# Norm constants and mean times power moved from VectorE to GpSimd in a small language tower on one core

## The chip, the core and the metric

The kernel runs on one core of a Trainium2 chip. A core has TensorE (PE: matrix products; PEld is its loading of weights), VectorE (DVE), ScalarE (ACT), GpSimd (POOL) and SyncE (SP, which issues the DMAs here). Each engine works through its own list of instructions in order and waits on semaphores where it needs another engine's result. SBUF is the on-chip memory, PSUM holds the results of matrix products. The metric is the device time of one execution, in microseconds; the median of a few runs is compared.

## What is computed

A token embedding with positions, one layer of attention with a feature map in place of the softmax (linear attention), a hidden layer with gelu, and a gated product with integers of eight bits in place of the activations and weights. The input has 16 rows of 256 tokens; the width D is 256. What matters for the change are the four layer norms, each over the 256 numbers of a token:

```python
def _layernorm(x, axis=-1, eps=1e-05):                  # norm 1 (before attention) and norm 4 (before the gated product)
    m = jnp.mean(x, axis=axis, keepdims=True)
    v = jnp.var(x, axis=axis, keepdims=True)
    return (x - m) / jnp.sqrt(v + eps)
...
    def _layernorm(x, gamma, beta):                     # norm 2 (after attention) and norm 3 (after the hidden layer)
        return (x - mu) * jax.lax.rsqrt(var + EPS_LN) * gamma + beta
...
    h = _L0_tok_ref(x, ...)
    h = h + _L0_attn_ref(_layernorm(h), ...)
    h = h + _L0_ffn_ref(_layernorm(h), ...)
```

## The kernel before

A row of 256 tokens is two tiles of 128 tokens (NT = 2), so a norm's statistics of a row are 128 x 2 numbers. The kernel is written engine by engine, with every wait and signal by hand. There are four stages: constants and weights (to about 36 us), attention (an iteration t for each row, 20 in all), hidden layer (again 20), gated and last product.

An iteration of a stage works on several rows at once. In attention's iteration t, row t is embedded and gets its first norm, row t - 1 its keys, queries and values, row t - 2 its features and the product of keys and values, row t - 3 its attention and output product, row t - 4 its second norm. Iterations 4 to 15 have all of them. The order within an iteration is fixed by the code of each engine, in `attention_pe`, `attention_act`, `attention_dve` and `attention_pool`; in the hidden stage by `hidden_dve`, `hidden_pool` and so on. `both_layers` strings the iterations together, the last attention ones being mixed with the first hidden ones.

A norm runs in steps. DVE takes the statistics (bn_stats, then bn_aggr into `mv`: mean and variance), adds epsilon (`veps`, lines 1163, 1209, 1278 and 1287), POOL raises to the power -1/2 (`power`, line 1452, into `rstd`), DVE makes `nmr` = -mean x power (lines 1204, 1218, 1294, 1299), and the normalisation is value x rstd + nmr: on ACT for norm 1 (line 822), on POOL for norm 2 (line 1473), on DVE for norms 3 and 4 (lines 1305, 1311). Norm n signals `agn`, `vepsn`, `rstdn` and `nmrn` in turn.

The other lines that are spoken of: on PE, line 465 turns the normalised row, line 486 makes the features of the keys, 531 those of the queries, 566 the product of keys and values (kv), and line 414 is a helper for all products in three parts (high x high, high x low, low x high), the output product of an iteration being its last. On DVE, line 1121 bounds the features, 1114 compares the tokens of the next row with the table's rows, 1223 makes the low half of aT (the attention result turned, which the output product needs), 1232 the low half of some query features, 1247 a low half of the hidden layer, 1320 another. On ACT, line 748 takes the exponential for the keys, 762 makes the high half of the query features. On POOL, line 1467 adds the output bias to the residual, 1476 and 1513 multiply by gamma, 1484 and 1515 add beta, 1490 and 1493 subtract for the low half of the query features.

Of the kernel before, what the change touches and what calls it, by code (L numbers as in the profile page):

```python
# [28 lines left out]
def language_tower(nc, x, table, lev_emb, prec_emb, scale_w, freq_adj, comb_w, proj, wqkvT, woT, b_out,  # L29
# [24 lines left out]
    with ExitStack() as ctx:  # L54
# [111 lines left out]
        mhalf = sb("mhalf", [P, NT], F32)  # L166

# [780 lines left out]
        def _(dve):  # L948
# [82 lines left out]
            link(dve.memset(mhalf[:, :], -0.5))  # L1031
            dve.wait_ge(sem("tab_hi"), 1)
# [90 lines left out]
            def attention_dve(t, u, part=ALL):  # L1123
# [36 lines left out]
                s = t - 4  # L1160
                if live(s, B) and part in (ALL, "first"):
                    after(dve, "ag2", s + 1)
                    TS(veps[:, 1, :], mv[:, 1, :, 1], EPS_LN, None, ALU.add).then_inc(sem("veps2"), 1)
# [36 lines left out]
                s = t - 4  # L1200
                if live(s, B) and part in (ALL, "first"):
                    after(dve, "rstd2", s + 1)
                    after(dve, "yn", NT * s)
                    STT(out=nmr[:, 1, :], in0=mv[:, 1, :, 0], scalar=-1.0, in1=rstd[:, 1, :], op0=ALU.mult, op1=ALU.mult
                        ).then_inc(sem("nmr2"), 1)
                s = t
                if live(s, B):
                    after(dve, "ag1", s + 1)
                    TS(veps[:, 0, :], mv[:, 0, :, 1], EPS_LN, None, ALU.add).then_inc(sem("veps1"), 1)  # L1209
# [4 lines left out]
                s = t  # L1214
                if live(s, B):
# [22 lines left out]
            def hidden_dve(t, u, part=ALL):  # L1238
# [53 lines left out]
                if live(s, B):  # L1292
                    after(dve, "rstd3", s + 1)
                    STT(out=nmr[:, 0, :], in0=mv[:, 0, :, 0], scalar=-1.0, in1=rstd[:, 0, :], op0=ALU.mult, op1=ALU.mult
                        ).then_inc(sem("nmr3"), 1)
                s = t - 4
                if live(s, B):
                    after(dve, "rstd4", s + 1)
                    STT(out=nmr[:, 1, :], in0=mv[:, 1, :, 0], scalar=-1.0, in1=rstd[:, 1, :], op0=ALU.mult, op1=ALU.mult
                        ).then_inc(sem("nmr4"), 1)  # L1300
                s = t - 3
                if live(s, B):
                    after(dve, "nmr3", s + 1)
                    for k in range(NT):
                        TS(y2[:, k, :], y2[:, k, :], rstd[:, 0, k:k + 1], nmr[:, 0, k:k + 1], ALU.mult, ALU.add
                           ).then_inc(sem("y2n"), 1)
                s = t - 4
                if live(s, B):
                    after(dve, "nmr4", s + 1)
                    for k in range(NT):  # L1310
                        TS(x_all[:, ds(s * (NT * D) + k * D, D)], h_all[:, ds(s * (NT * D) + k * D, D)],  # L1311
                           rstd[:, 1, k:k + 1], nmr[:, 1, k:k + 1], ALU.mult, ALU.add).then_inc(sem("x3"), 1)
# [124 lines left out]
        def _(pool):  # L1437
# [11 lines left out]

            def power(n, s):  # L1450
# [4 lines left out]
            def attention_pool(t, u, part=ALL):  # L1455
# [4 lines left out]
                if live(s, B):  # L1460
                    after(pool, "yn", NT * s)
                    power(2, s)
# [123 lines left out]
```

## Time and profile before

| | us |
|---|---|
| median of 3 runs (592.59 to 594.16) | 594.12 |
| the profiled execution, its own time | 593.93 |
| its span, first to last instruction | 592.1 |
| TensorE busy | 475.5 (80%) |
| VectorE busy | 501.1 (85%) |
| ScalarE busy | 379.1 (64%) |
| GpSimd busy | 280.5 (47%) |

The rows come from this one profiled execution; times are microseconds from the span's start. A busy share is an average over stages that have different limits, so windows of a single stage are read, then who waits for whom in it. The chain of waits is the work that ended last, followed back from release to release. Instructions that follow each other on an engine overlap a little: the next one's start can stand before the end of the one ahead of it.

### The profile page before, as it was taken

Reading aid. Unit: us, or ns where it says so; the run is one execution under the profiler, and the core shown is the slowest. Engines: PE = TensorE matmul, PEld = TensorE weight load, DVE = VectorE, ACT = ScalarE, POOL = GpSimd, SP = SyncE. Lnnn points to the kernel's source line nnn. Section 1 sums busy time; section 2 is a strip of 40 time slices with the busy share of each in tenths; the row PEclk is TensorE's granted clock in tenths of the full one; section 3 lists DMA queues with packets and bytes.
Section 4 is the critical chain, followed back from the end, with each engine's and each line's share of the span. In section 5 each row is a group of like instructions: output and inputs, shape, how many; then the busy total and the mean of one; then the engine's idle time right before and its main releaser. Section 6 shows DMA issues by size and latency. Waiting matters only on the chain.

```text
span 592.1 us, 15533 instructions
## 1 busy us (share of the span) xinstructions
PE 475.5 (80%) x5927; PEld 377.5 (64%) x5932; DVE 501.1 (85%) x1083; ACT 379.1 (64%) x573; POOL 280.5 (47%) x247
## 2 busy tenths in 40 slices
PE   0056998888888888878998999999999247785786
PEld 0045787777777777767887988888988123332343
DVE  8747799999999999886668999999998839999697
ACT  1617887777777777775644657654643447774992
POOL 2001356666666666677375665676665412220000
PEclk9978999999999999997999999999999669999599
DMA  5250100000000100000032000000100000000134
GB/s 138 66 177 19 20 20 21 23 20 22 20 20 19 48 7 2 3 11 25 4 113 99 19 19 24 32 19 20 37 1 2 0 0 2 0 0 0 37 106 142
DMA packets 17456, 20.08 MB, mean 34 GB/s; under 512 B 2389, under 2 KB 14466, under 8 KB 17410
## 3 DMA queue, kind: packets, MB, share of 16 engines
q1 hardware_dynamic: 17410, 19.46, 10.3%
q8 instruction: 30, 0.49, 0.3%
q14 instruction: 16, 0.13, 0.1%
HBM read 11.05 MB, written 4.21 MB: 26 GB/s over the span
## 4 chain that ended last, share of the span: by engine, by line
PE 27%; issue 25%; DVE 24%; POOL 10%; ACT 9%; SPq 2%; DMA 2%; DVEq 1%; POOLq 0%; ACTq 0%
PE bank L414 17%; POOL rstd L1452 4%; POOL work L1473 2%; DVE work L1121 2%; ACT work L748 2%; SPq L323 2%; PE bank L486 2%; DVE x_all L1311 2%; PE bank L696 2%; DVE stats L1175 2%; DVE work L1223 1%; POOL hid_w L1531 1%; DMA work<-x_all 1%; PE bank L465 1%; DVE stats L1273 1%
## 5 line engine op out<-in xcount | busy, mean ns | idle before, releaser
L1452 POOL TENSOR_TENSOR rstd<-veps,mhalf 128x2 f32<-128x2 f32 x64 | 53.2, 840 | 95.2 <-DVE veps L1209 55.3
L858 ACT ACTIVATE work<-bank,b_c 128x256 f32<-128x256 f32 x128 | 52.5, 469 | 65.6 <-PE bank L414 65.6
L1121 DVE SCALAR_TENSOR_TENSOR work<-work,bank 128x1024 f32<-128x1024 f32 x64 | 76.5, 1216 | 16.4 <-ACT work L756 14.4
L414 PE MATMUL bank<-work,hid_w 128*128 128x256 f16 x768 | 86.5, 273 | 2.9 <-DVE work L1320 2.0
L414 PE MATMUL bank<-hid_w,work 128*128 128x256 f16 x768 | 86.3, 273 | 0.0
L414 PEld LDWEIGHTS bank<-work,hid_w 128*128 128x128 f16 x768 | 74.7, 98 | 12.8 <-DVE work L1320 3.2
L414 PEld LDWEIGHTS bank<-hid_w,work 128*128 128x128 f16 x768 | 75.1, 98 | 8.6
L756 ACT ACTIVATE work<-bank,cols 128x1024 f32<-128x1024 f32 x32 | 33.9, 1111 | 32.0 <-PE bank L531 32.0
L414 PE MATMUL bank<-work,wqkv_hl 128*128 128x256 f16 x384 | 49.6, 282 | 4.7 <-DVE work L1142 4.7
L414 PEld LDWEIGHTS bank<-work,wqkv_hl 128*128 128x128 f16 x384 | 37.4, 101 | 15.3 <-DVE work L1142 5.1
L1493 POOL TENSOR_TENSOR work<-work 128x1024 f16<-128x1024 f32 x16 | 34.1, 2130 | 26.7 <-ACT work L762 26.7
L1247 DVE TENSOR_TENSOR work<-work 128x1024 f16<-128x1024 f32 x32 | 40.3, 1260 | 6.0 <-ACT work L863 5.9
L696 PE MATMUL bank<-wdT,x_all 128*128 128x256 bf16 (+1 forms) x192 | 32.4, 311 | 12.1 <-DVE x_all L1402 7.1
L920 ACT ACTIVATE wqkv_hl<-bank,gscale 128x512 f32<-128x512 f32 (+1 forms) x48 | 30.9, 652 | 16.3 <-PE bank L678 15.2
L414 PE MATMUL bank<-wo_hl,work 128*128 128x256 f16 x192 | 23.6, 272 | 18.4 <-DVE work L1223 18.4
L1375 DVE SCALAR_TENSOR_TENSOR work<-bank,gscale,wqkv_hl 128x512 f32 (+3 forms) x48 | 33.8, 706 | 5.0 <-ACT wqkv_hl L920 5.0
L678 PE MATMUL bank<-hid_w,wgT 128*128 128x512 bf16 (+1 forms) x110 | 27.7, 361 | 12.6 <-DVE work L1375 10.9
L748 ACT ACTIVATE work<-bank,cols 128x1024 f32<-128x1024 f32 x32 | 33.9, 1111 | 4.7 <-PE bank L486 4.7
L497 PE MATMUL bank<-tab_hl,work 128*128 128x256 f16 x128 | 21.1, 292 | 17.5 <-DVE work L1114 17.5
L696 PEld LDWEIGHTS bank<-wdT,x_all 128*128 128x128 bf16 (+1 forms) x192 | 17.7, 106 | 26.9 <-issue 17.3
L1515 POOL TENSOR_TENSOR work<-work,beta_r 128x512 f32<-128x512 f32 x16 | 34.2, 2135 | 1.3
L762 ACT ACTIVATE work<-work 128x1024 f16<-128x1024 f32 x32 | 34.1, 1066 | 0.7 <-DVE work L1121 0.7
(214 smaller groups left out, 1146.6 us busy)
## 6 DMA issues: line engine op xcount, KB each, us to landing
work<-x_all SPq DMA_DIRECT2D x16, 256.0 KB, 2.4
out_h<-x_all SPq DMA_DIRECT2D x7, 512.0 KB, 2.9
tokb<-in_x SPq DMA_DIRECT2D x16, 128.0 KB
tokb<-in_x SPq DMA_DIRECT2D x16, 122.0 KB
x_all<-in_w1T SPq DMA_DIRECT2D x1, 1024.0 KB, 4.9
x_all<-in_w2T SPq DMA_DIRECT2D x1, 1024.0 KB, 7.4
h_all<-in_wqkvT SPq DMA_DIRECT2D x1, 768.0 KB, 7.6
work<-in_w_down SPq DMA_DIRECT2D x1, 704.0 KB, 7.1
```

What stands on the lines that cost most here:

```text
L414: mm = pe.matmul(dst, lhs[a], rhs[b], start=first and n == 0, stop=last and n == 2)
L696: return pe.matmul(bank2[u][:, k * D:(k + 1) * D], lhs, rhs, start=start, stop=stop)
L748: A(kfeat[u][k].rearrange("p a n -> p (a n)"), bank2[k][:, :], ACT.Exp, bias=cols[:, 5:6]).then_inc(sem("kexp"), 1)
L756: A(feat[2 + k].rearrange("p a n -> p (a n)"), bank2[k][:, :], ACT.Exp, bias=cols[:, 5:6]).then_inc(sem("qexp"), 1)
L762: A(qf[0][:, 4 * k:4 * k + 4, :], feat[2 + k], ACT.Copy).then_inc(sem("qf_hi"), 1)
L858: A(hid[k][:, g, :], bank2[k][:, g * S:(g + 1) * S], ACT.Gelu, scale=1.0 / WEIGHT_UP, bias=b1_c[:, c:c + 1]).then_inc(sem("gelu"), 1)
L1121: STT(out=f, in0=f, scalar=1.0, in1=bank2[k][:, :], op0=ALU.min, op1=ALU.max).then_inc(sem(name), 1)
L1247: TT(hid_hl[w][1][:, 4 * k:4 * k + 4, :], hid[k], hid_hl[w][0][:, 4 * k:4 * k + 4, :], ALU.subtract).then_inc(sem("hid_lo"), 1)
L1375: STT(out=work[:, ds(s * PW + i * BT, n)], in0=gated_banks(i)[1][:, 0:n], scalar=gscale[:, 1, i:i + 1], in1=silu[:, i % SILUS, 0:n], op0=A ...
L1452: pool.tensor_tensor(rstd[:, (n - 1) % 2, :], veps[:, (n - 1) % 2, :], mhalf[:, :], ALU.pow).then_inc(sem(f"rstd{n}"), 1)
L1493: pool.tensor_tensor(qf[1][:, 4:8, :], feat[3], qf[0][:, 4:8, :], ALU.subtract).then_inc(sem("qf_lo1"), 1)
L1515: pool.tensor_tensor(h1[w], h1[w], rows(beta_r[:, :]), ALU.add).then_inc(sem("h1_beta"), 1)
```

## The change

For norms 1 and 2, POOL now adds epsilon (a tensor-tensor with a constant tile `eps_ln`) in a new function `deviation`, which then calls `power`; for norm 1 it also makes nmr, one column at a time. For norms 2, 3 and 4 there is no nmr any more: the normalisation subtracts the mean and multiplies with the power. For norms 3 and 4 epsilon stays on DVE. On POOL, norm 1's `deviation` now stands behind the second norm's normalisation and ahead of its product with gamma; `power` stood behind that product. DVE's bn_aggr of norms 1 and 2 gets a wait for the last reader of the previous row's statistics.

```diff
@@ setup, on DVE
+            link(dve.memset(eps_ln[:, :], EPS_LN))
@@ attention_dve
                     after(dve, "bn2", s + 1)
+                    after(dve, "x2_mul", s)
                     for k in range(NT):
                         ins = dve.bn_aggr(mv[:, 1, k, :], stats[:, 1, k, :])
...
-                    after(dve, "ag2", s + 1)
-                    TS(veps[:, 1, :], mv[:, 1, :, 1], EPS_LN, None, ALU.add).then_inc(sem("veps2"), 1)
...
                     after(dve, "bn1", s + 1)
+                    after(dve, "nmr1", s)
...
-                    after(dve, "rstd2", s + 1)
-                    after(dve, "yn", NT * s)
-                    STT(out=nmr[:, 1, :], in0=mv[:, 1, :, 0], scalar=-1.0, in1=rstd[:, 1, :], op0=ALU.mult, op1=ALU.mult
-                        ).then_inc(sem("nmr2"), 1)
...
-                    TS(veps[:, 0, :], mv[:, 0, :, 1], EPS_LN, None, ALU.add).then_inc(sem("veps1"), 1)
...
-                    after(dve, "rstd1", s + 1)
-                    after(dve, "x1", NT * s)
-                    STT(out=nmr[:, 0, :], in0=mv[:, 0, :, 0], scalar=-1.0, in1=rstd[:, 0, :], op0=ALU.mult, op1=ALU.mult
-                        ).then_inc(sem("nmr1"), 1)
@@ hidden_dve (norm 4 likewise, into x_all)
                     after(dve, "rstd3", s + 1)
-                    STT(out=nmr[:, 0, :], in0=mv[:, 0, :, 0], scalar=-1.0, in1=rstd[:, 0, :], op0=ALU.mult, op1=ALU.mult
-                        ).then_inc(sem("nmr3"), 1)
...
-                        TS(y2[:, k, :], y2[:, k, :], rstd[:, 0, k:k + 1], nmr[:, 0, k:k + 1], ALU.mult, ALU.add
+                        TS(y2[:, k, :], y2[:, k, :], mv[:, 0, k, 0:1], rstd[:, 0, k:k + 1], ALU.subtract, ALU.mult
@@ gpsimd
+            def deviation(n, s):
+                i = n - 1
+                after(pool, f"ag{n}", s + 1)
+                pool.tensor_tensor(veps[:, i, :], mv[:, i, :, 1], eps_ln[:, :], ALU.add).then_inc(sem(f"veps{n}"), 1)
+                power(n, s)
+                if n == 1:
+                    pool.wait_ge(sem("setup_done"), 1)
+                    after(pool, "rstd1", s + 1)
+                    for k in range(NT):
+                        ins = pool.tensor_scalar(nmr[:, 0, k:k + 1], mv[:, 0, k, 0:1], rstd[:, 0, k:k + 1], -1.0, ALU.mult,
+                                                 ALU.mult)
+                    ins.then_inc(sem("nmr1"), 1)
@@ attention_pool
                     after(pool, "yn", NT * s)
-                    power(2, s)
+                    deviation(2, s)
...
-                    after(pool, "nmr2", s + 1)
+                    after(pool, "rstd2", s + 1)
...
-                        pool.tensor_scalar(y[:, k, :], y[:, k, :], rstd[:, 1, k:k + 1], nmr[:, 1, k:k + 1],
-                                           ALU.mult, ALU.add).then_inc(sem("yn"), 1)
+                        pool.tensor_scalar(y[:, k, :], y[:, k, :], mv[:, 1, k, 0:1], rstd[:, 1, k:k + 1],
+                                           ALU.subtract, ALU.mult).then_inc(sem("yn"), 1)
+                s = t
+                if live(s, B):
+                    after(pool, "x1", NT * s)
+                    deviation(1, s)
+                s = t - 4
+                if live(s, B):
                     after(pool, "yn", NT * s + NT)
                     pool.tensor_tensor(y, y, rows(gamma_r[:, :]), ALU.mult).then_inc(sem("x2_mul"), 1)
-                s = t
-                if live(s, B):
-                    after(pool, "x1", NT * s)
-                    power(1, s)
```

What follows are instructions in the order in which they stand on an engine; line numbers of the changed kernel are its own, and work stands for many buffers. First POOL in the attention loop, before:

```order
L1452 TENSOR_TENSOR rstd<-veps,mhalf 128x2
L68 ISA
L1467 TENSOR_TENSOR work<-work,bout_r 128x512
L1473 TENSOR_SCALAR work<-work,rstd,nmr 128x256 x2
L68 REGISTER_ALU
L1476 TENSOR_TENSOR work<-work,gamma_r 128x512
L68 REGISTER_ALU x2
L1452 TENSOR_TENSOR rstd<-veps,mhalf 128x2
L1484 ISA
L1484 TENSOR_TENSOR x_all<-work,beta_r 128x512
```

POOL at the same place now:

```order
L1428 TENSOR_TENSOR veps<-mv,eps_ln 128x2
L1440 TENSOR_TENSOR rstd<-veps,mhalf 128x2
L68 ISA
L1455 TENSOR_TENSOR work<-work,bout_r 128x512
L1461 TENSOR_SCALAR work<-work,mv,rstd 128x256 x2
L68 REGISTER_ALU x2
L1428 TENSOR_TENSOR veps<-mv,eps_ln 128x2
L1440 TENSOR_TENSOR rstd<-veps,mhalf 128x2
L1434 TENSOR_SCALAR nmr<-mv,rstd 128x1 x2
L68 REGISTER_ALU
L1470 TENSOR_TENSOR work<-work,gamma_r 128x512
L1474 ISA
```

The first norm's power stood between gamma and beta; with its epsilon and two nmr products it now stands ahead of gamma, and beta (line 1474) follows gamma directly.

DVE in the attention loop, from the first norm's statistics to the low half of aT, before:

```order
L1191 BN_AGGR mv<-stats 128x2 x2
L1198 TENSOR_TENSOR work<-bank,zinv 128x256 x2
L1204 SCALAR_TENSOR_TENSOR nmr<-mv,rstd 128x2
L1209 TENSOR_SCALAR veps<-mv 128x2
L1121 SCALAR_TENSOR_TENSOR work<-work,bank 128x1024
L68 ISA
L1114 TENSOR_SCALAR work<-tokb,cols 128x256 x2
L68 REGISTER_ALU
L1218 SCALAR_TENSOR_TENSOR nmr<-mv,rstd 128x2
L1223 TENSOR_TENSOR work<-bank,work 128x512
```

and now:

```order
L1191 BN_AGGR mv<-stats 128x2 x2
L1198 TENSOR_TENSOR work<-bank,zinv 128x256 x2
L1123 SCALAR_TENSOR_TENSOR work<-work,bank 128x1024
L68 ISA
L1116 TENSOR_SCALAR work<-tokb,cols 128x256 x2
L1207 TENSOR_TENSOR work<-bank,work 128x512
```

Three instructions on norms are gone between the statistics and the low half of aT (line 1207 now), the last of them a wait for POOL's power.

DVE in the hidden stage, around the normalisations of norms 3 and 4, before:

```order
L1278 TENSOR_SCALAR veps<-mv 128x2
L1284 BN_AGGR mv<-stats 128x2 x2
L1287 TENSOR_SCALAR veps<-mv 128x2
L1247 TENSOR_TENSOR work<-work 128x1024
L1294 SCALAR_TENSOR_TENSOR nmr<-mv,rstd 128x2
L1299 SCALAR_TENSOR_TENSOR nmr<-mv,rstd 128x2
L1305 TENSOR_SCALAR work<-work,rstd,nmr 128x256 x2
L1311 TENSOR_SCALAR x_all<-h_all,rstd,nmr 128x256 x2
```

and now:

```order
L1262 TENSOR_SCALAR veps<-mv 128x2
L1268 BN_AGGR mv<-stats 128x2 x2
L1271 TENSOR_SCALAR veps<-mv 128x2
L1231 TENSOR_TENSOR work<-work 128x1024
L1279 TENSOR_SCALAR work<-work,mv,rstd 128x256 x2
L1285 TENSOR_SCALAR x_all<-h_all,mv,rstd 128x256 x2
```

Both nmr products are gone, and norm 3's normalisation follows the hidden layer's low half directly, with a wait for norm 3's power alone.

## Rows read from the trace of the kernel before

**Rows 1.** Windows: busy time (and instructions) by engine, granted TensorE clock, DMA.

```profile
core 0: us, PE busy (x) PEld busy (x) DVE busy (x) ACT busy (x) POOL busy (x), PEclk, DMA share, GB/s
90.40:247.27 156.87, 139.99 (x2618) 120.24 (x2619) 141.29 (x329) 120.81 (x188) 104.75 (x100) 1.00 0.06 19
389.00:454.40 65.40, 65.26 (x598) 58.73 (x599) 60.26 (x138) 34.38 (x65) 42.27 (x31) 1.00 0.05 17
```

**Rows 2.** List of waits: who waits for whom: us in total, times, longest.

```profile
POOL work L1473 <- DVE nmr L1204: 34.9, 16, 2.6
...
PE bank L414 <- DVE work L1223: 18.4, 13, 1.6
...
PE bank L414 <- DVE work L1320: 2.0, 3, 0.9
```

**Rows 3.** Chain of waits in one attention iteration: start, us, what.

```profile
201.80 0.76 POOL rstd L1452
...
203.73 0.69 DVE work L1223
```

**Rows 4.** Timeline of DVE there: start, us, instruction, [idle before <- releaser].

```profile
198.31 0.18 DVE L1191 BATCH_NORM_AGGREGATE mv<-stats 128x2 f32<-128x6 f32 x2
...
201.16 1.10 DVE L1114 TENSOR_SCALAR work<-tokb,cols 128x256 f16<-128x256 int32 x2
202.68 1.13 DVE L1218 SCALAR_TENSOR_TENSOR nmr<-mv,rstd 128x2 f32<-128x2 f32 x1 [0.42 <-POOL rstd L1452]
```

**Rows 5.** Timeline of POOL in the same iteration.

```profile
192.54 2.13 POOL L1493 TENSOR_TENSOR work<-work 128x1024 f16<-128x1024 f32 x1 [1.86 <-ACT work L762]
...
195.58 1.29 POOL L1467 TENSOR_TENSOR work<-work,bout_r 128x512 f32<-128x512 f32 x1
199.39 1.10 POOL L1473 TENSOR_SCALAR work<-work,rstd,nmr 128x256 f32<-128x256 f32 x2 [2.52 <-DVE nmr L1204]
200.57 1.28 POOL L1476 TENSOR_TENSOR work<-work,gamma_r 128x512 f32<-128x512 f32 x1
...
202.52 1.27 POOL L1484 TENSOR_TENSOR x_all<-work,beta_r 128x512 f32 x1
203.75 1.16 POOL L1490 TENSOR_TENSOR work<-work 128x512 f16<-128x512 f32 x1
```

**Rows 6.** Timeline of PE: iteration 3's output product, then kv and output product here.

```profile
75.93 1.48 PE L414 MATMUL bank<-wo_hl,work 128*128 128x256 f16 x12
...
202.02 1.10 PE L566 MATMUL bank<-work 128*32 128x64 f32 x64
204.56 0.71 PE L414 MATMUL bank<-wo_hl,work 128*128 128x256 f16 x5 [1.43 <-DVE work L1223]
```

**Rows 7.** Timeline of ACT in the same iteration.

```profile
193.76 2.12 ACT L748 ACTIVATE work<-bank,cols 128x1024 f32<-128x1024 f32 x2 [0.32 <-PE bank L486]
...
201.84 1.08 ACT L762 ACTIVATE work<-work 128x1024 f16<-128x1024 f32 x1
203.89 1.09 ACT L822 ACTIVATE work<-h_all,nmr,rstd 128x256 f32 x2 [0.98 <-issue]
```

**Rows 8.** Two lines on POOL over the span: ns min/median/max.

```profile
L1452 POOL TENSOR_TENSOR rstd<-veps,mhalf x64: 690/706/1771, 36.5 to 472.2; 128x2 f32<-128x2 f32 x64
...
L1445 POOL MEMSET work<- x6: 152/338/498, 1.4 to 3.4; 128x32 f32 x2, 128x480 f32 x2, 128x272 f16 x2
```

**Rows 9.** Timeline of DVE in one hidden iteration.

```profile
384.27 0.15 DVE L1294 SCALAR_TENSOR_TENSOR nmr<-mv,rstd 128x2 f32<-128x2 f32 x1
...
385.01 0.73 DVE L1305 TENSOR_SCALAR work<-work,rstd,nmr 128x256 f32<-128x256 f32 x2
...
387.27 1.21 DVE L1247 TENSOR_TENSOR work<-work 128x1024 f16<-128x1024 f32 x1
```

**Rows 10.** Timeline of POOL in that hidden iteration.

```profile
387.28 2.34 POOL L1515 TENSOR_TENSOR work<-work,beta_r 128x512 f32<-128x512 f32 x1
```

**Rows 11.** Timeline of POOL after TensorE's last hidden product.

```profile
467.27 1.36 POOL L1513 TENSOR_TENSOR work<-work,gamma_r 128x512 f32<-128x512 f32 x1 [0.92 <-DVE work L1305]
```

**Rows 12.** Timeline of DVE in the first attention iteration.

```profile
36.13 0.17 DVE L1209 TENSOR_SCALAR veps<-mv 128x2 f32<-128x2 f32 x1
```

More of the change, by code:

```diff
@@ L166, in language_tower @@
         mhalf = sb("mhalf", [P, NT], F32)
+        eps_ln = sb("eps_ln", [P, NT], F32)
         psum = [ctx.enter_context(nc.psum_tensor(f"bank{i}", [P, 1024 if i < 4 else 512], F32)) for i in
@@ L1159, in attention_dve @@
                     ins.then_inc(sem("kv_lo"), 1)
-                s = t - 4
-                if live(s, B) and part in (ALL, "first"):
-                    after(dve, "ag2", s + 1)
-                    TS(veps[:, 1, :], mv[:, 1, :, 1], EPS_LN, None, ALU.add).then_inc(sem("veps2"), 1)
                 s = t - 2
@@ L1199, in attention_dve @@
                            zinv[:, k, :].unsqueeze(2).to_broadcast([P, H, HD]), ALU.mult).then_inc(sem("an"), 1)
-                s = t - 4
-                if live(s, B) and part in (ALL, "first"):
-                    after(dve, "rstd2", s + 1)
-                    after(dve, "yn", NT * s)
-                    STT(out=nmr[:, 1, :], in0=mv[:, 1, :, 0], scalar=-1.0, in1=rstd[:, 1, :], op0=ALU.mult, op1=ALU.mult
-                        ).then_inc(sem("nmr2"), 1)
-                s = t
-                if live(s, B):
-                    after(dve, "ag1", s + 1)
-                    TS(veps[:, 0, :], mv[:, 0, :, 1], EPS_LN, None, ALU.add).then_inc(sem("veps1"), 1)
                 s = t - 2
@@ L1298, in hidden_dve @@
                     after(dve, "rstd4", s + 1)
[L1299 to L1304, printed above, removed]
-                        TS(y2[:, k, :], y2[:, k, :], rstd[:, 0, k:k + 1], nmr[:, 0, k:k + 1], ALU.mult, ALU.add
[L1306 to L1309, printed above, removed]
                     for k in range(NT):
                         TS(x_all[:, ds(s * (NT * D) + k * D, D)], h_all[:, ds(s * (NT * D) + k * D, D)],
-                           rstd[:, 1, k:k + 1], nmr[:, 1, k:k + 1], ALU.mult, ALU.add).then_inc(sem("x3"), 1)
+                           mv[:, 1, k, 0:1], rstd[:, 1, k:k + 1], ALU.subtract, ALU.mult).then_inc(sem("x3"), 1)
                 s = t - 1
@@ L1448, in _ @@
             pool.wait_ge(sem("setup_done"), 1)
+            def deviation(n, s):
[6 more added lines that the diff above has]
+                    after(pool, "rstd1", s + 1)
+                    for k in range(NT):
+                        ins = pool.tensor_scalar(nmr[:, 0, k:k + 1], mv[:, 0, k, 0:1], rstd[:, 0, k:k + 1], -1.0, ALU.mult,
+                                                 ALU.mult)
+                    ins.then_inc(sem("nmr1"), 1)
             def power(n, s):
@@ L1470, in attention_pool @@
                     pool.wait_ge(sem("setup_done"), 1)
-                    after(pool, "nmr2", s + 1)
+                    after(pool, "rstd2", s + 1)
                     for k in range(NT):
-                        pool.tensor_scalar(y[:, k, :], y[:, k, :], rstd[:, 1, k:k + 1], nmr[:, 1, k:k + 1],
-                                           ALU.mult, ALU.add).then_inc(sem("yn"), 1)
-                    after(pool, "yn", NT * s + NT)
-                    pool.tensor_tensor(y, y, rows(gamma_r[:, :]), ALU.mult).then_inc(sem("x2_mul"), 1)
+                        pool.tensor_scalar(y[:, k, :], y[:, k, :], mv[:, 1, k, 0:1], rstd[:, 1, k:k + 1],
+                                           ALU.subtract, ALU.mult).then_inc(sem("yn"), 1)
                 s = t
@@ L1479, in attention_pool @@
                     after(pool, "x1", NT * s)
-                    power(1, s)
+                    deviation(1, s)
+                s = t - 4
+                if live(s, B):
+                    after(pool, "yn", NT * s + NT)
+                    pool.tensor_tensor(y, y, rows(gamma_r[:, :]), ALU.mult).then_inc(sem("x2_mul"), 1)
                 s = t - 4
```

3 lines of the change are left out of this document (1 added, 2 removed).

## The prediction

> **What bounds the kernel now.** I read the stage windows first. Between 90.40 and 247.27 us, eleven iterations of the attention loop (14.26 us each), TensorE is busy for 139.99 of 156.87 us; in the later hidden stage it is busy for 65.26 of 65.40 us, so it alone bounds that one. In both its granted clock is 1.00 [rows 1]. So the question for the attention loop is what TensorE's missing microseconds wait for. The list of waits answers it: 18.4 us in 13 waits of the output product for DVE L1223, the low half of aT; POOL waits 34.9 us in 16 waits for DVE L1204, the second norm's mean times power; in the hidden stage TensorE waits only 2.0 us in 3 waits, for DVE L1320 [rows 2]. The chain of waits through one iteration shows why L1223 is late: it runs through POOL's normalisation and product with gamma to the first norm's power at 201.80, and only then to L1223 at 203.73 [rows 3].
>
> Follow that iteration on the engines. POOL has its second power and the residual (L1467) done at 196.87, then stands idle for 2.52 us until DVE reaches nmr L1204 at the end of its queue [rows 5]. Then come normalisation (1.10), gamma (1.28), and behind them the first norm's power. On DVE the first norm's statistics were ready at 198.49 (L1191), yet nmr L1218 can start only at 202.68, and its two elements take 1.13 us [rows 4]: it ends at 203.81, with POOL's beta product L1484, which ran from 202.52 to 203.79 [rows 5]. In the same way the compare pair L1114 takes 1.10 us while gamma runs until 201.85 [rows 4, 5]. So large POOL products hold DVE's small instructions up. L1223 stands behind all this; TensorE finished kv (L566) at 203.12 and waits 1.43 us for it [rows 6]. The iteration just before POOL's norm work begins is a natural test: there the output product starts at 75.93, with no wait named [rows 6].
>
> **Attention loop, twelve full iterations.** On DVE the change removes both epsilon additions and both nmr products (about 0.16 each, and 1.13 for the held one), on POOL it adds one epsilon addition for each norm and two one-element nmr products for the first. Prices of these four: no row shows one. Below stands the shortest memset on POOL, 152 ns, above it the power on two elements, median 706 ns [rows 8]. The two subtractions of 512 and 1024 elements, 1.16 and 2.13 us [rows 5], give a line that meets zero elements at about 0.18, so I take 0.2 for an addition; for an nmr product I take 0.3, between the memset and the 0.55 of one normalising tensor-scalar (1.10 for two). Hand-overs on POOL are 0.08 (200.49 to 200.57), from DVE to POOL 0.18 (199.21 to 199.39).
>
> New layout on the same clock. POOL's L1493 ends at 194.67 and may come 0.3 later, since ACT's copies move (below). Epsilon 0.2, power 0.71, residual 1.29 and normalisation 1.10 with hand-overs end near 198.4; nothing waits for DVE there any more. The first norm's statistics are ready at 198.49; epsilon ends at 198.87, power (0.75) at 199.70, the two nmr at 200.38. ACT asks for nmr only when its query copy (L762 from 201.84) is done, at about 202.8, so the normalised row comes from 202.82 instead of 203.89 [rows 7]. Even at 0.7 for each of the four, POOL would be ready at about 202.2. Gamma now runs 200.38 to 201.66. DVE issues the compare at 201.16, is held until gamma ends, and finishes the pair 0.41 later, as before (201.85 to 202.26): 202.07. L1223 (0.68) then ends near 202.7, and 0.14 later, at 202.84, the output product could start. TensorE is busy with kv until 203.12, so its own queue is the next thing late: the 1.43 us go, with 0.3 us to spare. ACT starts the row 0.31 ahead of the output product instead of 0.67 ahead; the 0.36 eats the 0.32 it idles before the key exponentials [rows 7], and I leave 0.05 per iteration for it. POOL's queue stays covered: 104.75 us in eleven iterations is 9.5 each [rows 1], and 1.0 more still fits into 12.8. What is queued behind the moved power on POOL (gamma, beta, the two subtractions) comes about a microsecond later than it could, and TensorE asks for those subtractions only in the next iteration's product. Sum: 12 x (1.43 - 0.05) = 16.6 us. Bounds: 18.4 (every wait) above, 9 below (rival one at its middle price).
>
> **Hidden stage and tail.** Here DVE loses nmr L1294 and L1299, so normalisation L1305 starts at 384.27, right behind L1247, instead of 385.01 [rows 9], 0.74 earlier, because it needs only the third norm's power. TensorE's waits for DVE here are three, of at most 0.9 and 2.0 us in all [rows 2]; two iterations of 0.74 close the longest, so I take 1.9 (bounds 0 and 2.0). After TensorE's last work the same 0.74 shows openly: POOL idles 0.92 for L1305 ahead of gamma at 467.27 [rows 11], and so one iteration earlier. I take 1.5 for the tail, last nmr included (bounds 0.3 and 1.9). Later iterations are full of TensorE work: nothing.
>
> A port question decides whether L1305 really starts then: the second power (L1452) is still running. In the attention loop the compare pair ended at 202.26, inside a power that ran 201.80 to 202.56 [rows 3, 4], so a power does not hold DVE off for its length. The Trainium skill (SBUF — State Buffer, Who interferes with whom) says that the pair of ports which DVE and GpSimd share is held for a whole instruction, the other engine blocking fully. By that rule L1305 would gain only 0.1 an iteration here and less in the tail, and the sum would be some 2 us higher, about 576.5. The row above speaks against it for so short a POOL instruction, and I go by the row.
>
> **Startup.** In the first iteration the norm lies open on the path: epsilon 0.17 at 36.13 [rows 12] and nmr 0.15 become 0.2 and 0.6, with another hand-over: +0.5 (bounds 0 and +1.5 with all at the memset's or the power's price). The last row's second norm saves an nmr and pays a POOL epsilon: 0 (bounds ±0.3). The memset of the epsilon constants stands ahead of a wait for ACT: 0.
>
> Sum: 593.93 (the profiled run; 0.19 under the median of 594.12) - 16.6 - 1.9 - 1.5 + 0.5 = 574.4.
>
> **Rivals.** One: the compare is caught by the beta product too. Beta now follows gamma directly. If POOL gets the port between the two halves of the compare, DVE waits for 1.27 more: the output product starts at 203.6 to 203.9 instead of 203.13, 0.47 to 0.76 lost in each of twelve iterations, 5.6 to 9.1, so 580 to 583.5. For it: L1218 was held by exactly this product. Against it: in the hidden stage DVE's L1247 issues at 387.27 behind a held instruction, POOL's beta at 387.28, and it is beta that stretches, to 2.34 us from 1.27 [rows 9, 10, 5]. It decides itself by about 0.01 us, and a cheap nmr (under about 0.18) would let gamma end before the compare and put beta ahead of its second half.
>
> Two: in the hidden stage the second power is delayed by L1305, which now follows L1247 without a gap; then L1311 and gamma come late, the 1.9 and about 1 of the tail are lost: 577.3. Against it the same rows 3 and 4.
>
> Three, slower: POOL becomes the bound. 9.5 us of work, four small instructions at a price p and about 1.0 of hand-overs exceed today's 14.26 if p is over 0.93. At 1.1 that is 0.7 an iteration over twelve: about 602. Against it: the dearest small row, the power, has a median of 0.706, and its longest, 1.771, was one held up [rows 8].
>
> Four: the waits close only by half, because a wait hidden right behind L1223 (kv's operands, ACT's chain) takes over: 593.93 - 9 = about 585. Rows 6 at 75.93 speak against it.
>
> **How the numbers follow.** Forecast (572 to 576.5) 0.60, rival one 0.18, rival two 0.11, rival four 0.07, rival three 0.04. The predicted time is the forecast's 574.4. The range begins at 571.5 (593.93 less 18.4, 2.0 and 1.9) and ends at 582, which takes in rival two and most of rival one; left out are rivals three and four, the upper end of one and some chance of a still larger gain, about 0.2. A measurement of this kernel can tell about 0.3%, 1.8 us. Faster 0.95; same 0.02 and slower 0.03 share rival three.
>
> **What would show it.** In the profile after: the attention loop's period near 12.85; no TensorE wait for the low half of aT; POOL's normalisation without its 2.52 us of idle time; the first norm's nmr on POOL ending two microseconds before ACT's row; the compare pair still near 0.9 to 1.1 us (over 2 would be rival one); POOL's one-element instructions under 0.7 us; L1305 directly behind L1247. The forecast is wrong if DVE or ACT waits newly appear between kv and the output product, or if the period stays above 13.3.

## The result and the profile after

The changed kernel took 587.7 us (median; 587.1 to 589.3) where the kernel before took 594.1 (592.6 to 596.9) on the same chip: a ratio of 0.989, interval [0.985, 0.993]. The forecast was 574.4, its range 571.5 to 582. So it is faster, as forecast, but by 1.1%, a third of the forecast gain, and the time lies above the range. A profiled run of 588.11 us is read against the one of before.

Cut at starts of TensorE's products, the two spans compare like this. Attention goes from the first output product to the thirteenth (twelve periods), hidden from the third row's down product (the second of the hidden layer's two) to the fifteenth's (twelve more), the tail from there to the product that turns the maxima (L651 before, L652 after).

| us | before | after | difference | forecast |
|---|---|---|---|---|
| startup, to the first output product | 75.93 | 77.84 | +1.91 | +0.5 |
| attention, twelve periods | 171.34 | 156.29 | -15.05 | -16.6 |
| between the two loops | 68.31 | 69.52 | +1.21 | 0 |
| hidden, twelve periods | 133.39 | 139.57 | +6.18 | -1.9 |
| tail | 26.28 | 26.49 | +0.21 | -1.5 |
| rest | 116.84 | 116.59 | -0.25 | 0 |
| span | 592.1 | 586.3 | -5.8 | -19.5 |

So the gain came in attention, and the hidden stage gave 6.2 us back. The windows of the two stages and of the late hidden iterations, in the columns of [rows 1]:

```profile
core 0: us, PE busy (x) PEld busy (x) DVE busy (x) ACT busy (x) POOL busy (x), PEclk, DMA share, GB/s
91.06:234.13 143.07, 140.11 (x2619) 120.66 (x2619) 133.97 (x285) 118.81 (x187) 129.04 (x144) 1.00 0.07 21
303.64:443.22 139.58, 133.97 (x1199) 117.56 (x1196) 132.52 (x259) 75.32 (x143) 72.74 (x60) 0.99 0.06 20
368.00:434.00 66.00, 63.15 (x571) 55.43 (x570) 64.24 (x129) 35.65 (x67) 34.50 (x29) 1.00 0.06 21
```

In attention TensorE does the same 140 us of work in 143 instead of 157. In the late hidden iterations, where it was busy for 65.26 of 65.40 us [rows 1], it now stands still for some 4%, and VectorE is the busier one, with 64.24 of 66.00. VectorE has less to do than before (259 instructions in twelve periods, 280 before) and yet is busy 10 us longer (132.52; 122.84 before). The list of waits, against [rows 2]:

```profile
PE bank L415 <- DVE work L1294: 6.4, 11, 1.4
PE bank L415 <- DVE work L1207: 3.5, 12, 0.7
```

L1207 (L1223 before) is the low half of aT: 18.4 us of waiting are down to 3.5. L1294 (L1320 before) is the low half of x2T in the hidden stage: 2.0 have become 6.4.

One attention iteration of the changed kernel on POOL, then on VectorE (against [rows 4, 5]):

```profile
201.95 2.43 POOL L1461 TENSOR_SCALAR work<-work,mv,rstd 128x256 f32<-128x256 f32 x2
204.34 0.20 POOL L1428 TENSOR_TENSOR veps<-mv,eps_ln 128x2 f32<-128x2 f32 x1
204.62 0.71 POOL L1440 TENSOR_TENSOR rstd<-veps,mhalf 128x2 f32<-128x2 f32 x1
205.51 0.49 POOL L1434 TENSOR_SCALAR nmr<-mv,rstd 128x1 f32<-128x1 f32 x2 [0.18 <-POOL rstd L1440]
205.96 1.27 POOL L1470 TENSOR_TENSOR work<-work,gamma_r 128x512 f32<-128x512 f32 x1
207.41 1.38 POOL L1474 TENSOR_TENSOR x_all<-work,beta_r 128x512 f32 x1 [0.18 <-POOL work L1470]
```

```profile
206.13 1.52 DVE L1116 TENSOR_SCALAR work<-tokb,cols 128x256 f16<-128x256 int32 x2
207.57 0.68 DVE L1207 TENSOR_TENSOR work<-bank,work 128x512 f16<-128x512 f32 x1
```

POOL no longer waits for VectorE. Its small instructions cost what was assumed (0.20 for an epsilon, about 0.26 for one nmr). But the pair of normalisations takes 2.43 instead of 1.10 [rows 5], and everything behind it is that much later: gamma begins at 205.96 and holds the compare pair, and L1207 still holds TensorE up, by 0.2 to 0.3 us in most iterations.

And one hidden iteration, on VectorE and on POOL (against [rows 9, 10]):

```profile
375.35 1.22 DVE L1231 TENSOR_TENSOR work<-work 128x1024 f16<-128x1024 f32 x1
376.49 0.73 DVE L1279 TENSOR_SCALAR work<-work,mv,rstd 128x256 f32<-128x256 f32 x2
377.29 2.78 DVE L1285 TENSOR_SCALAR x_all<-h_all,mv,rstd 128x256 f32<-128x256 f32 x2
379.99 1.21 DVE L1231 TENSOR_TENSOR work<-work 128x1024 f16<-128x1024 f32 x1
```

```profile
375.03 2.23 POOL L1440 TENSOR_TENSOR rstd<-veps,mhalf 128x2 f32<-128x2 f32 x2 [3.08 <-DVE veps L1262]
377.30 1.27 POOL L1503 TENSOR_TENSOR work<-work,gamma_r 128x512 f32<-128x512 f32 x1
378.65 1.27 POOL L1505 TENSOR_TENSOR work<-work,beta_r 128x512 f32<-128x512 f32 x1
```

L1279 (norm 3, L1305 before) does start right behind L1231, as forecast. But the second of the two powers ends only at 377.26, at the end of L1279; norm 4's normalisation L1285 (L1311 before) waits for it, and starts in the same hundredth as gamma. Its first half then takes as long as gamma, its second as long as beta: 2.78 us for two instructions of 0.40 each. So it goes in ten of the twelve periods; in the other two the first half runs unheld. From L1279's start to the next low half (L1231) it is 3.50 us; from the first nmr product to L1247 it was 3.00 [rows 9]. In the kernel before, norm 4's pair started 0.17 us ahead of gamma, and only its second half was held:

```profile
385.66 1.69 DVE L1311 TENSOR_SCALAR x_all<-h_all,rstd,nmr 128x256 f32<-128x256 f32 x2
```

```profile
385.83 1.37 POOL L1513 TENSOR_TENSOR work<-work,gamma_r 128x512 f32<-128x512 f32 x1 [0.92 <-DVE work L1305]
```

### The profile page after: what moved, and what is told of

The parts are those of the page before. It is cut to its first block, busy times and chain, and to the rows that moved or that the text cites. A ratio compares the mean times of both kernels' runs of the same rounds, so it can differ in the third digit from the quotient of the medians.

```text
span 586.3 us, 15493 instructions
## 1 busy us (share of the span) xinstructions
PE 480.4 (82%) x5932; PEld 379.1 (65%) x5932; DVE 500.0 (85%) x988; ACT 377.4 (64%) x573; POOL 306.0 (52%) x311
## 4 chain that ended last, share of the span: by engine, by line
issue 19%; DVE 16%; POOL 7%; PE 6%; ACT 1%; DMA 1%; SPq 1%; DVEq 0%; POOLq 0%
PE bank L415 5%; POOL rstd L1440 4%; DVE x_all L1285 4%; DVE stats L1257 2%; DVE stats L1238 1%; POOL hid_w L1521 1%; DVE work L1306 1%; DVE x_all L1390 1%; DVE work L1294 1%; DVE amax L1299 1%; DMA work<-x_all 1%; PE bank L697 1%; DVE x_all L1380 1%; SPq L324 1%; ACT x_all L933 1%
## 5 line engine op out<-in xcount | busy, mean ns | idle before, releaser
L415 PE MATMUL bank<-hid_w,work 128*128 128x256 f16 x768 | 88.0, 276 | 0.0
L1440 POOL TENSOR_TENSOR rstd<-veps,mhalf 128x2 f32<-128x2 f32 x64 | 55.8, 880 | 38.3 <-DVE veps L1262 32.8
L1231 DVE TENSOR_TENSOR work<-work 128x1024 f16<-128x1024 f32 x32 | 40.1, 1252 | 8.4 <-ACT work L864 8.1
L1510 POOL TENSOR_TENSOR work<-work,b_r 128x512 f32<-128x512 f32 x16 | 21.3, 1332 | 49.3 <-DVE work L1306 49.3
L1285 DVE TENSOR_SCALAR x_all<-h_all,mv,rstd 128x256 f32<-128x256 f32 x32 | 40.1, 1293 | 1.8 <-POOL rstd L1440 0.8
L697 PE MATMUL bank<-wdT,x_all 128*128 128x256 bf16 (+1 forms) x192 | 30.7, 299 | 12.8 <-DVE x_all L1376 7.1
L1461 POOL TENSOR_SCALAR work<-work,mv,rstd 128x256 f32<-128x256 f32 x32 | 38.9, 1220 | 0.4 <-POOL rstd L1440 0.4
L679 PE MATMUL bank<-hid_w,wgT 128*128 128x512 bf16 (+1 forms) x112 | 29.0, 370 | 12.0 <-DVE work L1349 10.7
```

The lines of the kernel that those rows point to most:

```text
L415: mm = pe.matmul(dst, lhs[a], rhs[b], start=first and n == 0, stop=last and n == 2)
L697: return pe.matmul(bank2[u][:, k * D:(k + 1) * D], lhs, rhs, start=start, stop=stop)
L1231: TT(hid_hl[w][1][:, 4 * k:4 * k + 4, :], hid[k], hid_hl[w][0][:, 4 * k:4 * k + 4, :], ALU.subtract).then_inc(sem("hid_lo"), 1)
L1440: pool.tensor_tensor(rstd[:, (n - 1) % 2, :], veps[:, (n - 1) % 2, :], mhalf[:, :], ALU.pow).then_inc(sem(f"rstd{n}"), 1)
L1461: pool.tensor_scalar(y[:, k, :], y[:, k, :], mv[:, 1, k, 0:1], rstd[:, 1, k:k + 1], ALU.subtract, ALU.mult).then_inc(sem("yn"), 1)
```

## The experiments

All ratios are to the kernel before; the changed kernel has 0.989. Stage times are cut as in the table above. The expectations of the first three count the hidden stage over a longer stretch, 139.3 us in the kernel before (315.10 to 454.40) and 145.5 in the changed one.

**Hidden stage undone.** Both nmr products and the multiply-add form are put back on VectorE in the hidden stage, as before the change (the lines of norm 3 are shown); the attention loop keeps the change.

```diff
+ STT(out=nmr[:, 0, :], in0=mv[:, 0, :, 0], scalar=-1.0, in1=rstd[:, 0, :], op0=ALU.mult, op1=ALU.mult
+     ).then_inc(sem("nmr3"), 1)
...
- TS(y2[:, k, :], y2[:, k, :], mv[:, 0, k, 0:1], rstd[:, 0, k:k + 1], ALU.subtract, ALU.mult
+ TS(y2[:, k, :], y2[:, k, :], rstd[:, 0, k:k + 1], nmr[:, 0, k:k + 1], ALU.mult, ALU.add
...
```

> The changed kernel with the hidden stage as it was: mean times power (two nmr products) back on VectorE, normalisations again in multiply-add form; the attention loop keeps the change. Theory (without the nmr product, norm 3's normalisation follows the low half of the hidden values directly, holds the second power off, and norm 4's normalisation then meets gamma and beta on POOL and is held by both): the hidden stage goes back to about 139.5 us from 145.5, norm 4's second half alone is held, and the time is about 581.5 (580 to 583). Rival (the loss in the hidden stage comes from what the attention loop hands over, a different phase or a lower TensorE clock): the hidden stage stays at 144 to 146 us, the time at 587 to 588.

Measured: 581.1 us, ratio 0.978 [0.976, 0.980]; hidden 133.39, attention 156.28. Without the hidden stage's own part of the change the 6.2 us are gone, and attention keeps its gain; the clock's share in the 6.2 is told at the end.

**Hidden stage alone.** The kernel before with those same lines changed.

> The kernel before with the hidden stage's part of the change alone: no nmr products there, mean subtracted while normalising. Theory: the hidden stage becomes VectorE-bound with a period near 11.3 us and the change loses 5 to 7 us by itself, plus about 1 in the tail: about 600 (598 to 601). Rival (the hidden part is harmless, and the loss needs the attention part): 592.5 to 594.5, hidden stage at 139 to 140 us.

Measured: 597.3 us, ratio 1.007 [1.004, 1.009]; hidden 138.12, TensorE waiting 5.8 us in 10 waits for the low half of x2T there. By itself this part makes the kernel slower, though by 3.5 us, less than theory had: the hidden stage loses 4.7, and the last stage, which the change doesn't touch, is 1.5 shorter in this profile (115.33).

**Norm 4 first.** The changed kernel with the two normalisations exchanged on VectorE's queue.

```diff
+ after(dve, "rstd4", s + 1)
+ TS(x_all[:, ds(s * (NT * D) + k * D, D)], h_all[:, ds(s * (NT * D) + k * D, D)],
...
  after(dve, "rstd3", s + 1)
  TS(y2[:, k, :], y2[:, k, :], mv[:, 0, k, 0:1], rstd[:, 0, k:k + 1], ALU.subtract, ALU.mult
...
- after(dve, "rstd4", s + 1)
- TS(x_all[:, ds(s * (NT * D) + k * D, D)], h_all[:, ds(s * (NT * D) + k * D, D)],
...
```

> The changed kernel, with norm 4's normalisation (x_all) ahead of norm 3's (y2) on VectorE's queue in the hidden stage; the same instructions otherwise. Theory (it is the meeting of norm 4's normalisation with gamma and beta that costs): the second power ends about 0.55 us behind the low half of the hidden values, then four halves of 0.40 run with no POOL product beside them, 2.1 us in place of 3.5, VectorE has slack again and TensorE bounds the stage: hidden stage 139 us or less, time about 580.5 (579 to 582.5). Rival (VectorE loses by the arithmetic form or by the clock): 586 to 589. Second rival (gamma and beta, now 1.3 us later, make the next iteration's sum of residual and norm late): 583 to 587.

Measured: 578.3 us, ratio 0.973 [0.971, 0.976], a little under the theory's range; hidden 132.19. One iteration on VectorE and on POOL (L1279 is now norm 4, L1285 norm 3):

```profile
373.07 0.74 DVE L1279 TENSOR_SCALAR x_all<-h_all,mv,rstd 128x256 f32<-128x256 f32 x2 [0.58 <-POOL rstd L1440]
373.72 0.73 DVE L1285 TENSOR_SCALAR work<-work,mv,rstd 128x256 f32<-128x256 f32 x2
374.37 1.22 DVE L1231 TENSOR_TENSOR work<-work 128x1024 f16<-128x1024 f32 x1
```

```profile
374.53 2.19 POOL L1503 TENSOR_TENSOR work<-work,gamma_r 128x512 f32<-128x512 f32 x1 [1.50 <-DVE work L1285]
```

All four halves run at 0.40, and now it is POOL's gamma that is held, by L1231, and TensorE has no wait left in the twelve periods. The same instructions in another order are worth 9 us, 7.4 of them in this stage's profile.

**One nmr back.** Of the hidden stage only norm 3's nmr product returns; norm 4 keeps the form with the mean as an operand.

> The changed kernel with the third norm's nmr product alone back on VectorE (and its normalisation in multiply-add form); the fourth norm still subtracts its mean and has no nmr. Theory (what mattered was the gap: the nmr product must wait for the first power, lets the second power finish, and norm 4's first half then starts ahead of gamma): 3.50 us from the low half of the hidden values to the end of the normalisations becomes 2.8 to 3.0, hidden stage 133 to 134 us for twelve periods (139.6 in the changed kernel, 133.4 with both products back), time 580 to 582.5. Rival (the form of norm 4's normalisation, with its mean as an operand, is what POOL holds up): hidden stage 137 to 140, time 585 to 588.

Measured: 579.2 us, ratio 0.976 [0.973, 0.979]; hidden 131.12, both under what theory had (580 to 582.5, 133 to 134); tail 25.36. So the form of norm 4's normalisation is not what loses. The product of 0.15 us is enough:

```profile
380.40 0.15 DVE L1278 SCALAR_TENSOR_TENSOR nmr<-mv,rstd 128x2 f32<-128x2 f32 x1
380.60 0.73 DVE L1284 TENSOR_SCALAR work<-work,rstd,nmr 128x256 f32<-128x256 f32 x2
381.25 1.68 DVE L1290 TENSOR_SCALAR x_all<-h_all,mv,rstd 128x256 f32<-128x256 f32 x2
```

```profile
381.41 1.37 POOL L1508 TENSOR_TENSOR work<-work,gamma_r 128x512 f32<-128x512 f32 x1 [0.36 <-DVE work L1284]
```

Norm 4's first half starts 0.16 us ahead of gamma and runs unheld; only the second half is caught.

**A wait only.** No work changes; VectorE waits for the fourth norm's power before it normalises the third norm.

```diff
+ after(dve, "rstd4", s + 1)
  after(dve, "rstd3", s + 1)
```

> The changed kernel with one wait more and not one instruction of work changed: VectorE waits for the fourth norm's power ahead of the third norm's normalisation in the hidden stage. Theory (what the removed nmr product gave was the gap of about 0.55 us in which the second power finishes; then norm 4's first half starts ahead of gamma): from the low half of the hidden values to the end of the normalisations 2.8 to 3.0 us in place of 3.50, twelve hidden periods 131 to 133.5 us, time 578.5 to 582. Rival (the form with the mean as an operand, or the missing nmr itself, is what loses): the wait adds its own 0.5 per iteration, twelve periods 140 to 146, time 588 to 594.

Measured: 582.2 us, ratio 0.981 [0.978, 0.984]; hidden 134.62, a little above the theory's 131 to 133.5, far from the rival's 140 to 146.

```profile
385.01 0.73 DVE L1282 TENSOR_SCALAR work<-work,mv,rstd 128x256 f32<-128x256 f32 x2 [0.58 <-POOL rstd L1443]
385.67 1.68 DVE L1288 TENSOR_SCALAR x_all<-h_all,mv,rstd 128x256 f32<-128x256 f32 x2
387.27 1.21 DVE L1231 TENSOR_TENSOR work<-work 128x1024 f16<-128x1024 f32 x1
```

```profile
385.83 1.37 POOL L1506 TENSOR_TENSOR work<-work,gamma_r 128x512 f32<-128x512 f32 x1 [0.85 <-DVE work L1282]
```

An added wait of 0.58 us makes the iteration shorter and the kernel 5.5 us faster, since norm 4's first half again starts ahead of gamma.

**POOL's price.** The normalisation on POOL as multiply and add, on the same operands (the output is not the reference's).

```diff
- ALU.subtract, ALU.mult).then_inc(sem("yn"), 1)
+ ALU.mult, ALU.add).then_inc(sem("yn"), 1)
```

> A price alone: the changed kernel with POOL's normalisation as multiply and add on the operands mean and power, so that the second norm's output is not the reference's; all else is the same. If the operation sets the price (subtract and multiply dearer than multiply and add), each of these instructions takes 0.55 to 0.57 us; if the operands do (a mean that lies beside the variance, two words apart, in place of nmr), they stay at 1.20 to 1.24.

Measured, in the lines by form of POOL in attention, of the changed kernel and of this one:

```profile
L1461 POOL TENSOR_SCALAR work<-work,mv,rstd 128x256 f32<-128x256 f32 x22 | 26.7, 1220 | 0.0
```

```profile
L1461 POOL TENSOR_SCALAR work<-work,mv,rstd 128x256 f32<-128x256 f32 x22 | 12.0, 552 | 0.0
```

1220 ns against 552: the pair of operations sets the price, not the operands. The single run took 582.3 us; in it attention took 153.59 and the stretch between the loops 67.07 instead of 69.52.

**POOL in multiply-add form.** The cheap pair of operations with the right output: the second norm's nmr pair is made on POOL too, and its normalisation multiplies and adds.

```diff
- pool.tensor_scalar(y[:, k, :], y[:, k, :], mv[:, 1, k, 0:1], rstd[:, 1, k:k + 1], ALU.subtract, ALU.mult)
+ pool.tensor_scalar(y[:, k, :], y[:, k, :], rstd[:, 1, k:k + 1], nmr[:, 1, k:k + 1], ALU.mult, ALU.add)
```

> The changed kernel, with POOL's normalisation of the second norm in multiply-add form as before the change, its nmr product (two instructions of one element) made on POOL too, as for the first norm. Theory (POOL's tensor-scalar with subtract and multiply on mean and power takes 1.22 us where multiply-add on power and nmr takes 0.56): POOL's norm chain shortens by 2 x 0.66 less 0.6 for the nmr pair, the attention period goes from 13.02 to 12.85 to 12.95, the stretch between the loops falls by about 1, and the time is about 585 (584 to 586.5). Rival (the longer normalisation was beside TensorE's work and costs nothing): 587 to 588.

Measured: 583.8 us, ratio 0.982 [0.979, 0.985]; attention 153.85, the gain of 2.4 larger than forecast, but 69.89 between the loops: no gain there. The nmr pair (two instructions of 0.265) is too small to be the 2.8 us between this and the run before, so why is not settled.

**Gamma first again.** The changed kernel with the first norm's epsilon, power and nmr behind the product with gamma.

```diff
- deviation(1, s)
  pool.tensor_tensor(y, y, rows(gamma_r[:, :]), ALU.mult).then_inc(sem("x2_mul"), 1)
+ deviation(1, s)
```

> The changed kernel with the first norm's epsilon, power and nmr behind POOL's product with gamma again, as the power stood before; the second norm's part and the hidden stage keep the change. If the gain of the attention loop came from the second norm alone (POOL no longer waits for VectorE's nmr at the end of its queue), gamma ends 1.6 earlier and nmr about 1.3 later, still ahead of ACT's row, the compare pair runs beside no product: twelve iterations in 153.5 to 156.5, time 585 to 588. If the move ahead of gamma is needed, as the prediction had it, the row and the low half of aT come later by 0.3 to 1.0 in each iteration: 160 to 168 for twelve, time 591 to 600.

Measured: 584.6 us, ratio 0.983 [0.980, 0.987]; attention 152.80, a little under the first expectation. The move ahead of gamma costs 3.5 us of attention; it isn't needed:

```profile
201.91 1.28 POOL L1466 TENSOR_TENSOR work<-work,gamma_r 128x512 f32<-128x512 f32 x1
203.15 0.20 POOL L1428 TENSOR_TENSOR veps<-mv,eps_ln 128x2 f32<-128x2 f32 x1
203.43 0.77 POOL L1440 TENSOR_TENSOR rstd<-veps,mhalf 128x2 f32<-128x2 f32 x1
204.38 0.50 POOL L1434 TENSOR_SCALAR nmr<-mv,rstd 128x1 f32<-128x1 f32 x2 [0.18 <-POOL rstd L1440]
```

```profile
203.29 0.61 DVE L1116 TENSOR_SCALAR work<-tokb,cols 128x256 f16<-128x256 int32 x2
203.81 0.68 DVE L1207 TENSOR_TENSOR work<-bank,work 128x512 f16<-128x512 f32 x1
```

Gamma now runs beside a VectorE instruction that it doesn't hold, and the compare pair runs beside the small ones, in 0.61. TensorE waits for L1207 only once, for 0.7 us, behind the twelve periods.

**Second norm only.** As the kernel just above, with the first norm's epsilon and nmr back on VectorE; POOL runs its power behind gamma, and beta right behind that.

> In the attention loop only the second norm changed (epsilon on POOL, mean subtracted there); the first norm's epsilon and nmr are on VectorE and its power is behind gamma, as before the change. The hidden stage keeps the change, so the time is to be held against 584.6 of the kernel with the first norm's three steps behind gamma. Theory (the nmr product on VectorE is issued as POOL's beta starts and is held by it for 1 us again, ahead of the low half of aT): 160 to 166 for twelve iterations, time 591 to 598. Rival (the second norm's shortcut alone brings the gain, the nmr product has slack): 152.5 to 156.5, time 584 to 588.

Measured: 589.4 us, ratio 0.993 [0.991, 0.995]; attention 159.25, just under the theory's range, and the time lies between both. It wasn't the nmr product that was held:

```profile
207.46 1.64 DVE L1116 TENSOR_SCALAR work<-tokb,cols 128x256 f16<-128x256 int32 x2
209.02 0.15 DVE L1212 SCALAR_TENSOR_TENSOR nmr<-mv,rstd 128x2 f32<-128x2 f32 x1
```

```profile
206.88 0.71 POOL L1450 TENSOR_TENSOR rstd<-veps,mhalf 128x2 f32<-128x2 f32 x1
207.56 1.38 POOL L1484 TENSOR_TENSOR x_all<-work,beta_r 128x512 f32 x1
```

Beta caught the second half of the compare. Taken in this order, attention's 15.05 are made up of 12.09 for the second norm (171.34 to 159.25), 6.45 for the first norm's small steps on POOL (to 152.80), less 3.49 for their place ahead of gamma.

**Both mends** (norm 4 first, and POOL in multiply-add form).

> Both mends together: norm 4's normalisation ahead of norm 3's in the hidden stage, and POOL's normalisation in multiply-add form with the nmr pair of both norms on POOL. If the two act in different stages, as theory has it, their gains on the changed kernel add (578.3 and 583.8 against 587.7): about 574.5 (573 to 576). If the second only hands its gain to the first's slack, or they meet in the stretch between the loops: 577 to 579.

Measured: 576.4 us, ratio 0.971 [0.969, 0.974]; attention 153.85 and hidden 132.12, each what it was alone. The time fell between the two expectations, 2.0 above what the two gains would add to (574.4).

**Gap and gamma first** (one nmr back, and the first norm behind gamma).

> Two undone parts together: the first norm's epsilon, power and nmr behind POOL's product with gamma, and the third norm's nmr product back on VectorE; the rest is the change. If their gains on the changed kernel (587.7 to 584.6, 587.7 to 579.2) add, since they act in different stages: attention 152.8 for twelve iterations, hidden stage 131 to 132, time 574.5 to 577. If the hidden stage's gain depends on the phase in which the attention loop hands over, or a lower TensorE clock takes it back: 578 to 581.

Measured: 575.8 us, ratio 0.970 [0.968, 0.972]; the two gains add (3.1 and 8.5 from 587.7 would be 576.1). Its hidden stage took 132.48, a little above the 131 to 132 expected. In the twelve periods of either stage its profile shows no wait of TensorE.

**The first iteration's norm on VectorE**, on top of that kernel.

```diff
+ if isinstance(t, int) and t == 0:
+     TS(veps[:, 0, :], mv[:, 0, :, 1], EPS_LN, None, ALU.add).then_inc(sem("veps1"), 1)
...
- deviation(1, s)
+ (power if isinstance(t, int) and t == 0 else deviation)(1, s)
```

> As the kernel before this one in this set (gap kept, gamma first), with epsilon and nmr of the very first iteration on VectorE as they were before the change, where nothing hides them. If the startup's loss is the price of POOL's small instructions and the clock that falls after the later start: the first output product at 75.9 to 76.9 instead of 77.8, 1 to 1.9 us less than that kernel. If only the price goes: 0.9 less. If the clock of the startup is set by something else: no difference beyond 0.5.

Measured: 574.6 us, ratio 0.967 [0.965, 0.970], the best version here, though its interval overlaps that of the kernel before it. The first output product starts at 76.96 instead of 77.78: the price went (0.82), the rest of the startup's 1.91 did not.

## Why the prediction was wrong

**Attention (-16.6; measured -15.05): mechanism right, size off by two terms.** The second norm's path on POOL closed most of TensorE's waits (18.4 us became 3.5). But "normalisation 1.10" was carried over for an instruction whose operations change: it takes 2.43, and the time of 0.3 to spare was gone. And the move ahead of gamma, on which the layout was built, put gamma under the compare (1.52 us for the pair, against 0.61 with gamma first); left behind gamma the same steps give 18.5 (171.34 to 152.80). No bound was set on the normalisation at all, though the trace held no row with a subtraction in such an instruction on POOL.

**Rival one** did not happen in the changed kernel, where the compare pair beat beta (1.52 for the pair, held by gamma). It is real: the second-norm-only kernel shows it.

**Hidden stage (-1.9; measured +6.18): this step failed.** The prediction said "L1305 starts at 384.27, right behind L1247 ... TensorE's waits for DVE here are three ... I take 1.9 (bounds 0 and 2.0)" and "a power does not hold DVE off for its length". The first half held: L1279 starts right behind L1231. What failed is what comes late next. The short nmr product had kept norm 4's first half 0.17 us ahead of gamma; without it the second power ends with L1279, both start together, and two halves are held in place of one. The prediction did name that place as rival two ("L1311 and gamma come late"), but priced it at the lost gain of 2.9; nothing below zero was allowed for in the hidden stage. VectorE had been busy for 60.26 of 65.40 us there [rows 1], 0.86 idle in each of six iterations; one more held half is 1.03 longer than 0.40, and it became the bound.

Of the 6.18, 3.6 are such waits of TensorE (2.0 in 3 waits before, 5.6 in 10 in the same twelve periods); 2.7 are its own work, busy for 133.97 instead of 131.26. 1.0 of these 2.7 stands at a clock of 1.00 too, beside the same waits, in the hidden-alone kernel (132.30) and in POOL's price run, whose hidden stage is the changed kernel's. The other 1.7 are the clock's: near the start of the stage it was 0.50 in the changed kernel, and 1.00 in the price run. That stretch of the changed kernel and the twelve periods of the price run, in the columns of [rows 1]:

```profile
304.20:307.40 3.20, 3.20 (x17) 2.28 (x15) 3.20 (x4) 0.24 (x1) 0.98 (x1) 0.50 0.02 5
```

```profile
297.80:435.73 137.93, 132.29 (x1198) 116.68 (x1196) 132.96 (x259) 75.42 (x144) 73.21 (x60) 1.00 0.06 20
```

So the step that failed costs 4.5 to 4.7 us of the stage by itself (137.93 and 138.12 instead of 133.39). The clock does not follow the waits for the low half: norm 4 first has none of them and 0.99 with 132.10 busy. TensorE had waited 2.0 us for a DMA just ahead of that stretch, and 1.4 in the price run; but in the kernel before it was 2.2, and the clock stayed at 1.00. What brought it down stays open.

**The rule that was set aside.** The rows of the hidden stage show L1285's halves at 1.43 and 1.42 us beside gamma and beta of 1.27, against 0.40 alone, and a power of 0.70 that ends 0.04 after L1279. The Trainium skill (SBUF — State Buffer, Who interferes with whom) says that VectorE in its two-port form and GpSimd lock the shared pair for a whole instruction; this trace agrees for these. Where the prediction asked, whether a power holds L1305 off, its row was right: L1279 started while the second power was still running. But it set the rule aside as a whole on one row of attention, where a compare pair ended inside a power; that row showed a power not holding VectorE, and said nothing of VectorE holding a power.

**Tail (-1.5; measured +0.21).** Same cause: gamma did come earlier, but L1285's pair takes 2.76 there. With one nmr back the tail is 25.36, 0.9 less than before, about what the prediction took as the gain of an earlier gamma.

**Between the loops (0; measured +1.21).** The prediction gave the last row's second norm 0 (bounds ±0.3) and had no other price there. 0.8 of it is a first wait for the low half of x2T (6.4 us in 11 waits over the span, 5.6 in 10 in the twelve periods), and TensorE's wait for L1198 is 0.9 instead of 0.4. Whether POOL's dearer normalisation adds to it is not shown: in POOL's price run the stretch fell by 2.45 from the changed kernel's, but in multiply-add form, with the same cheap pair, it did not.

**Startup (+0.5; measured +1.91): under-sized, and past its bound of +1.5.** The first row on ACT, before and after:

```profile
37.52 1.09 ACT L822 ACTIVATE work<-h_all,nmr,rstd 128x256 f32<-128x256 f32 x2 [2.66 <-DVE nmr L1218]
```

```profile
38.45 1.09 ACT L823 ACTIVATE work<-h_all,nmr,rstd 128x256 f32<-128x256 f32 x2 [3.40 <-POOL nmr L1434]
```

0.93 of it is the price of POOL's steps (the first epsilon took 0.36). The other 1.0 is not taken apart. TensorE's clock has a part in it, in a window behind 4.4 us in which TensorE had stood idle in both kernels, before and after:

```profile
58.30:62.00 3.70, 3.70 (x44) 2.96 (x44) 1.80 (x6) 3.04 (x4) 0.70 (x1) 1.00 0.00 0
```

```profile
58.30:62.00 3.70, 3.70 (x29) 2.18 (x28) 1.21 (x5) 1.13 (x2) 1.39 (x4) 0.53 0.00 0
```

At 0.53 the clock is near its lower level (1.2 of 2.4 GHz), where it was full before. With the first norm back on VectorE ACT's row is at 37.56 again, and this window still has 0.65; what decides when the clock returns was not settled. Each kernel has one profile, and kernels with the same startup differ: the first output product starts at 77.13 to 78.06 in the ten that make the first row's nmr on POOL, and at 75.93 to 76.96 in the four that make it on VectorE.

The forecast's 574.4 is reached (574.6), but only by the version with three pieces of the change taken back, so not by the way that the prediction saw.

## What to carry to other kernels

A small instruction that is removed may have been a spacer: before taking it out, look at what is released just behind it on the other engine, and ask which of two releases within 0.2 us will now come first. Cost an instruction by its operations too, not by its shape alone, and where an operation is new, bound it. When a change touches two stages, run each part alone: here one part was worth 15 us and another lost 5 to 6.

## What was not expected of the hardware

- On POOL subtract with multiply on 128x256 f32 takes 1220 ns, multiply with add 552, on the same operands.
- Recorded starts do not say who gets past: L1285 starts 6 ns ahead of gamma (377.290 and 377.296 in the trace) and is held for gamma's whole length.
- A power on two elements, 0.70 us alone, took 1.56 while VectorE's low half and both halves of L1279 followed one another without a gap, and ended 0.04 us after the last of them.
